# First chunk of a selective scan: delta and du formed by VectorE instead of GpSimd

**Profiler page.** The page is one execution under the profiler, slowest core; times in us unless marked ns, Lnnn a source line. Parts: engine busy times, 40 slices in busy tenths (PEclk is TensorE's granted clock), DMA queues, the critical chain, the costliest instruction groups (busy, mean ns, idle before and its releaser), DMA issues.

```text
span 891.8 us, 9031 instructions
## 1 busy us (share of the span) xinstructions
PE 832.0 (93%) x2704; PEld 482.1 (54%) x2704; DVE 662.7 (74%) x819; ACT 534.5 (60%) x906; POOL 658.6 (74%) x344
## 2 busy tenths in 40 slices
PE   6387866999999999999999999999999999999998
PEld 3132323556556565556555565556556655666664
DVE  3476877887898878987887878887889889833332
ACT  2669547865686467755786558656776566333221
POOL 1598849998689968996889869996989988940000
PEclk9698986999999999999999999999999999999999
DMA  6163211111022112211112102211121112000000
GB/s 196 50 200 116 62 47 62 47 41 54 16 69 71 37 35 73 60 55 41 49 60 59 47 13 72 72 48 36 49 71 48 48 46 74 24 1 12 0 1 12
DMA packets 33937, 48.48 MB, mean 54 GB/s; under 512 B 3232, under 2 KB 15840, under 8 KB 33760
## 3 DMA queue, kind: packets, MB, share of 16 engines
q1 hardware_dynamic: 33888, 47.90, 17.6%
HBM read 45.53 MB, written 2.36 MB: 54 GB/s over the span
## 4 chain that ended last, share of the span: by engine, by line
PE 85%; POOL 5%; ACT 4%; DVE 3%; issue 2%; DMA 1%; SPq 0%; ACTq 0%; POOLq 0%; DVEq 0%
PE acc L303 24%; PE xb L284 15%; PE xb L286 13%; PE xb L285 13%; PE xb L226 6%; PE b_bank L256 5%; POOL hc L822 3%; PE xb L262 2%; PE xb L242 2%; ACT p_tile L553 2%; PE xb L247 1%; PE xb L271 1%; PE xb L235 1%; DVE ring L673 1%; POOL gu_lo L849 1%
## 5 line engine op out<-in xcount | busy, mean ns | idle before, releaser
L822 POOL TENSOR_TENSOR hc<-ring,c_tile 128x1024 f32<-128x1024 f32 x121 | 287.6, 2378 | 80.5 <-DVE ring L673 71.6
L284 PE MATMUL xb<-h_hi,gu_hi 128*128 128x512 f32 x512 | 297.6, 581 | 4.3 <-DVE h_lo L702 2.0
L553 ACT ACTIVATE p_tile<-xb 128x512 f32<-128x512 f32 x256 | 151.8, 598 | 249.8 <-PE xb L286 241.6
L679 DVE TENSOR_TENSOR p_tile<-xb,p_tile 128x512 f32<-128x512 f32 x256 | 175.3, 685 | 119.9 <-PE xb L286 102.8
L303 PE MATMUL acc<-p_tile,wd 128*128 128x512 f32 x512 | 259.7, 592 | 0.0
L830 POOL TENSOR_TENSOR y<-y,hc 128x1024 f32<-128x1024 f32 x105 | 250.4, 2385 | 1.0
L673 DVE TENSOR_TENSOR_SCAN ring<-ring,carry,dbu 128x512 f32<-128x512 f32 x192 | 243.4, 1271 | 0.2
L661 DVE TENSOR_TENSOR dbu<-b_bank,du 128x1024 f32<-128x1024 f32 x128 | 157.5, 1230 | 61.8 <-PE b_bank L256 38.4
L286 PE MATMUL xb<-h_hi,gu_lo 128*128 128x512 f32 x512 | 203.1, 397 | 0.0
L285 PE MATMUL xb<-h_lo,gu_hi 128*128 128x512 f32 x512 | 202.4, 395 | 0.0
L529 ACT ACTIVATE ring<-delta,a_neg 128x512 f32<-128x512 f32 x256 | 170.4, 715 | 15.7 <-POOL delta L841 9.4
(11 more groups left out here) (83 smaller groups left out, 508.6 us busy)
## 6 DMA issues: line engine op xcount, KB each, us to landing
c_tile<-c_rows SPq DMA_DIRECT2D x128, 256.0 KB, 3.2
p_tile<-in_w_gu SPq DMA_DIRECT2D x8, 512.0 KB, 5.2
tok<-in_x SPq DMA_DIRECT2D x8, 256.0 KB, 4.4
x<-in_x SPq DMA_DIRECT2D x8, 256.0 KB, 2.9
wd<-in_w_d SPq DMA_DIRECT2D x1, 2048.0 KB, 9.8
out_tokens<-x SPq DMA_DIRECT2D x8, 256.0 KB, 3.6
c_tile<-in_conv_rows SPq DMA_DIRECT2D x1, 512.0 KB, 6.8
hc<-in_w_mod SPq DMA_DIRECT2D x1, 384.0 KB, 5.7
```

Of the source, the lines that this page charges most:

```text
L284: nc.tensor.matmul(to[:], w_hi, h2_hi[:, c % 2, :], start=True, stop=False)
L553: nc.scalar.activation(p_tile[:, q % GROUP, :], bank_of["g", q][:], ACT.Silu).then_inc(silu_done, 1)
L679: nc.vector.tensor_tensor(p, bank_of["u", q][:], p, ALU.mult).then_inc(p_ready, 1)
L822: nc.gpsimd.tensor_tensor(to, ring[:, s % SLOTS], c_tile[:, s % C_SLOTS].unsqueeze(1).to_broadcast([P, HALVES, L]), ALU.mult).then_inc(mul ...
```

**Old kernel.**

| | before |
|---|---|
| time, median of 3 runs | 894.29 us (891.77 to 895.35) |
| profiled execution, its own time | 893.55 us |
| its span | 891.8 us |
| PE busy | 832.0 us (93%) |
| POOL (GpSimd) busy | 658.6 us (74%) |
| DVE (VectorE) busy | 662.7 us (74%) |
| ACT (ScalarE) busy | 534.5 us (60%) |
| mean granted TensorE clock | 0.971 |
| chain that ended last, by engine | PE 85%, POOL 5%, ACT 4%, DVE 3%, issue 2%, DMA 1% |

**Task.**

```python
# B=2, S=2048, H=128; D=256 channels, N=16 states, R=64, conv K=4; NE=8 experts, F=512
h = layernorm(x) * (1 + ca) + sa
xr = h @ W_in.T;  xs, res = xr[..., :D], xr[..., D:]
xc = silu(causal_depthwise_conv(xs, conv_w) + conv_b)
dt, Bm, Cm = split(xc @ W_x.T, [R, N, N])
delta = softplus(dt @ W_dt.T + b_dt)
A = -exp(A_log)
# per state n:  h = exp(delta * A) * h + (delta * xc) * Bm;   y += h * Cm
y = selective_scan(xc, delta, A, Bm, Cm)
x = x + ga * ((y * silu(res)) @ W_out.T)
h = layernorm(x) * (1 + cb) + sb
x = x + gb * sum_e((silu(h @ Wg[e]) * (h @ Wu[e])) @ Wd[e])
```

**Change tried.** The first chunk's `delta` and `du` are formed by VectorE, each as two instructions of 128x512, ahead of its first scan step. GpSimd forms those of chunks 1 to 7 as before.

```diff
@@ block.vector @@
+            def first_delta():
+                dve.wait_ge(sp_ready, 1)
+                for hf in range(HALVES):
+                    last = nc.vector.tensor_tensor(delta[:, hf, :], z_pos[:, hf, :], log_part[:, hf, :], ALU.add)
+                last.then_inc(delta_ready, 1)
+                dve.wait_ge(delta_ready, 1)
+                for hf in range(HALVES):
+                    last = nc.vector.tensor_tensor(du[:, 0, hf, :], delta[:, hf, :], xc[:, hf, :], ALU.mult)
+                last.then_inc(du_ready, 1)
...
+            first_delta()
             for s in range((NC * NB + BEHIND + 1) // 2):
                 if s < STEPS:
                     mul(s)
@@ block.gpsimd @@
             def finish_delta(c):
-                if c > 0:
-                    pool.wait_ge(exp_done, N * c)
+                pool.wait_ge(exp_done, N * c)
                 pool.wait_ge(sp_ready, c + 1)
                 nc.gpsimd.tensor_tensor(delta[:], z_pos[:], log_part[:], ALU.add).then_inc(delta_ready, 1)
                 pool.wait_ge(delta_ready, c + 1)
...
             rstd(0, 0)
             rest_of_b(0, ln_ready[0], 1)
-            finish_delta(0)
             def places(here):
```

**Effect.** The kernel now needs 0.55% less time.

| | before | after |
|---|---|---|
| first comparison, medians | 894.82 us (4 runs, 891.77 to 895.41) | 889.29 us (4 runs, 888.51 to 889.91) |
| ratio, 95% interval | | 0.9945 [0.9920, 0.9969] |
| profiled execution, own time | 893.55 us | 888.51 us |
| its span | 891.8 us | 886.7 us |
| POOL busy | 658.6 us | 653.8 us |

The kernel became faster by 5.5 us in this first comparison, on the lower edge of the forecast range and by over twice the 2.4 us that were worked out.

A forecast was written before the change was run, and what follows sets the result against it. The prediction took one chain at about 30 to 35 us, logarithm, delta, du, first product, to hold the kernel. Shorter products (about 2.3 us) plus one handover (about 0.1) gave 894.3 - 2.4 = 891.9 us, range 889.3 to 894.6.

The forecast's parts named there:

- forecast range: Whole kernel: the predicted time of 891.9 us was given a range of 889.3 to 894.6 us.
- the 2.4 us that were worked out: At about 30 to 35 us: about 2.3 us from shorter products plus about 0.1 from one handover less.
- VectorE would need about 2.4 us for both products: First chunk's delta and du: two halves of 512 columns estimated at 1.2 us per pair on VectorE.
- one handover between engines less: Between the first chunk's products and the scan: one wait between engines drops out, worth about 0.1 us.
- the exponentials would not become the limit: ScalarE at the first scan step: starts 1.25 us earlier, first pair done at 32.7, before the first product ends at 33.8.
- nearly all of it would reach the end: Behind the start: GpSimd and TensorE follow in fixed order of work, so nearly the full 2.4 us is kept.
- the gain could be taken or added to by one or two microseconds through the granted clock: Behind the start: slack between stages or a lower granted clock elsewhere could take or add one or two microseconds.
- a gain of over 0.5%: Whole kernel: the outcome faster by over 0.5%, given a chance of 0.15.
- the half per cent: Whole kernel: the outcome within 0.5% of the time before, given a chance of 0.78.
- The rival that the shift would make new waits or bring the clock up later, at 896 us,: Between 60 and 250 us: new waits or a later TensorE clock rise cost more than is won; slower: 0.07.

**Why the prediction was right, and why the first measurement showed more.**

**The main cause is the one that was forecast: VectorE forms delta and du in 1.29 us each where GpSimd took 2.34 and 2.35 us, and the first scan step starts 2.26 us earlier behind the logarithm (2.68 us instead of 4.94).** With TensorE's idle gaps filled in both kernels, so that its clock stayed full up to 140 us, the kernel with the change took 883.87 us and the one without 886.36 us, a gain of 2.5 us (good to about 1.2 us either way) against a forecast of 2.4. With the change in place but VectorE's start held back by extra products until it was as late as before, the gain was gone (ratio to the kernel before 1.0002, 0.9988 to 1.0017). Moving delta alone brought the first step 1.08 us forward in its trace and the time down by 0.8 us (interval 0.5 to 2.4).

**That VectorE would need about 2.4 us for both products** was nearly right: it took 2.58 us. The size came from four products of 256 columns at 417 ns each. The products are 2.35 + 2.34 - 2.58 = 2.11 us shorter instead of 2.3, and one handover between engines less was worth 0.15 us instead of 0.1. The sum came out at 2.26 us, not 2.4.

**That the exponentials would not become the limit** held: ScalarE waited 1.42 us for delta instead of 2.57, and after the first product VectorE's scan began within 0.04 us in both traces.

**That nearly all of it would reach the end** held. In the traces of the two filled kernels the lead was 2.27 us at the first scan step and 2.25 us sixteen steps on, at the first step of the second chunk; 1.8 us of it were there at the end. It did not grow either, though GpSimd has two instructions less. Between 400 and 700 us TensorE was busy 299.26 of 300 us both before and after: there it has no idle time in which the lead could be lost.

**That the gain could be taken or added to by one or two microseconds through the granted clock** is what happened, and the first comparison went further: it showed 5.5 us, 3.1 more than the sum and a ratio of 0.9945 (0.9920 to 0.9969), while the forecast had given a gain of over 0.5% a chance of 0.15. The forecast had no price for what the slow clock does behind the start. Of the 5.1 us between the two traced executions, 1.36 us lie ahead of the changed code (a weight load of 4.75 instead of 5.69 us and 0.42 us in the first matmuls), 2.26 us are the change, and 1.5 us arose behind it. There the lead first fell to 0.81 us, where a group of matmuls took 3.19 instead of 1.98 us because part of it ran at the slow clock, and then rose to 3.7 us; a group at about 106 us ran mostly at the slow clock before and at full clock after, 4.47 against 2.77 us. Repeated with 9 runs against 20, the gain was 2.9 us (ratio 0.9965, 0.9950 to 0.9980), which is within the half per cent to which the forecast had given 0.78. Of the 2.7 us between the two comparisons 1.8 lie in the median of the kernel before (894.82 us of 4 runs, 893.01 of 20) and 0.9 in that of the kernel after (889.29 us of 4, 890.16 of 9). So the first 5.5 us were in part the draw of few runs; the intervals of the two comparisons overlap between 2.8 and 4.5 us. Taken together over all comparisons, the 13 runs of the kernel after average 889.7 us and the 43 of the kernel before 893.5, a gain of 3.7 us.

**The rival that the shift would make new waits or bring the clock up later, at 896 us,** was not seen in any run of the kernel with the change; the highest of its 13 took 892.17 us. A part of its mechanism was there: in the trace a group of matmuls that had run at full clock in the kernel before ran partly at the slow clock, and by the sixth scan step 1.45 of the 2.26 us were gone again; more than that came back behind it.

One explanation fell: that relieving GpSimd of two instructions is worth some 2.5 us by itself. With the start held back it brought nothing, or 1.1 us at the most that the interval allows. A second one got no support: that the length of the first idle gap of TensorE, which the change shortens from 9.5 to 7.3 us, sets what the slow clock costs. Filling that gap alone in the kernel before left the time at 893.49 against 893.01 us (ratio 1.0004, 0.9991 to 1.0017); the clock then fell about 4 us behind the last extra matmul, and the next group of matmuls still took 3.78 us.

**What stays open:** whether the shift also brings a steady saving through the clock. Measured from the end of the logarithm, the two traced executions with the change took 4.0 and 4.6 us longer to the end than their version with the gaps filled (857.94 and 858.53 less 853.92), and three that start late 6.0, 6.1 and 7.8 us longer than theirs (861.68, 861.78 and 863.54 less 855.71). The repeated comparison, 2.9 us with an interval from 1.8 to 4.5 us, allows for anything from nothing to some 2 us on top of the 2.26. The traces lean to a steady part: the group of matmuls at about 106 us took 2.81 to 3.68 us in all three that start late and 1.98 us in all three that start earlier. But they are one or two of each kernel, and no run keeps the start early while it moves the slow stretches.

**What to carry to other kernels.**

In a start-up chain, where one engine works and the one that waits for it is idle, give the link to the engine that does it fastest, even if that engine is busy later: only the first pass runs there, and here the 2.26 us won at the first step reached the end nearly in full. Before a gain of half a per cent is explained, subtract what happened ahead of the changed code, and repeat the runs; here 5.5 us in four runs of each were 2.9 us in the repetition. Where slow-clock stretches lie on the path, a comparison with the idle gaps filled in both versions shows a small effect more sharply than the kernels themselves do.

**What the runs showed of the hardware.**

Up to the end of the first logarithm, on code that all these kernels share, eight traces took between 28.02 and 30.16 us. The load of the modulation weights (384 KB) alone took 3.83 to 5.69 us.

The granted clock went down to 0.50 in stretches after TensorE had idled or been lightly used: in the kernel before after 9.54 us of idleness, but also at about 107 us, behind an idle gap of 2.08 us. The same gap of 2.10 us in the kernel after was not followed by a fall. Which stretches, and so which matmuls, differed between executions of nearly the same order and timing: the same four matmul passes took 1.98 us in one and 3.78 us in another, and two executions whose first steps started within 0.12 us of each other ended 1.9 us apart. The Trainium skill ("TensorE: Matmul & The Clock Gate", Part 1, What's actually happening) says that the monitor's window runs freely and isn't reset by the start of a kernel; that would fit the two traces of the kernel after, where one group took 3.19 us in one and 3.68 us in the other. It explains nothing in two others: in the kernel before and in the one with the first gap filled, whose logarithms ended 1.70 us apart, the group at about 106 us took 2.83 and 2.81 us. No run here shows the monitor itself.

Filling the gaps was worth 7.1 us, almost three times the change: with 34 matmuls whose results nobody reads the granted clock was 1.00 up to 140 us, in the stretches where it had been 0.74 to 0.92, and the kernel was faster. Filling the first gap alone (9.54 us) was worth nothing; the clock then fell about 4 us behind the last of the nine matmuls.
